# Row maximum over 48 keys per half block, and value rows spread to the block diagonal by ScalarE

## The diff under test

- The partition order of queries changes from (head, 32 queries) to (half of 16 queries, head, 16 queries), and that of the keys along the free axis likewise. A half block of 16 queries then finds the keys of its window in 48 adjacent ones per head (192 columns) instead of 64 (256 columns). The row scores are computed per half block, 32 x 64 pieces of the array, 8 instead of 4 a tile, each with its own mask matmul; the mask of the turned scores keeps its 4 matmuls, of 256 instead of 512 columns. VectorE's maximum reads 2 x 192 columns instead of 2 x 256.
- The transpose of q and k, the copy of the maxima and the queries in the turned scores take on the new order through their access patterns. The three parts of `qk` are now queries, previous keys, current keys.
- The values of a sequence are stored in 4 pieces and loaded in 2 of 32 KB to a compact tile `vraw`, and ScalarE writes them to the diagonal of `vext`, one activation per head with a per-partition scale `owner` of 1 or 0. Before, 4 loads of 32-byte pieces wrote `vext` directly.

```diff
@@ -19,10 +19,13 @@
 CH = P // WIN
+HALF = WIN // 2
 TPS = SEQ // P
...
 QF, KF = HEADS * HD, KV * HD
+SEG, NEAR = KV * HALF, 3 * KV * HALF
+A_Q, A_PREV, A_CUR = 0, P, 2 * P
 RF = QF + KF
@@ -53,12 +56,13 @@
 (L_TY, L_XN2, L_TX2, L_RT, L_RANK, L_SCAT) = (14, 19, 20, 20, 23, 28)
+L_VCUT = 9
 STEPS = NT + L_SCAT
...
 C_FIRST = 36
-MEM = 8
+MEM = 5
 S_MOE = NT + L_PV
@@ -143,10 +147,10 @@
 def kernel_body(nc, x, w_proj, rope, gain, wo_self, wo_pair, mix_self, mix_pair, w_router,
-                w_gu, w_dn, ident_in, eyes_in, masks_in, selg_in, tri_in, region_in, cells_in, out):
+                w_gu, w_dn, ident_in, eyes_in, masks_in, selg_in, owner_in, tri_in, region_in, cells_in, out):
     xs_dram = nc.dram_tensor("expert_in", (BASE * P, DIM), F32, kind="Internal").ap()
     ys_dram = nc.dram_tensor("expert_out", (LIVE * P, DIM), F32, kind="Internal").ap()
-    v_dram = nc.dram_tensor("v_rows", (TOK, KF), F32, kind="Internal").ap()
+    v_dram = nc.dram_tensor("v_rows", (SEQS, KV, WIN, CH, TPS * HD), F32, kind="Internal").ap()
     xs_rows = xs_dram.rearrange("(r p) d -> r p d", p=P)
@@ -168,7 +172,7 @@
         ident = sb("ident", [P, P])
-        eyes, masks = sb("eyes", [P, P], BF16), sb("masks", [P, 3, 4 * P], BF16)
+        eyes, masks = sb("eyes", [P, P], BF16), sb("masks", [P, 2, 4 * P], BF16)
         selg, selr = sb("selg", [P, P]), sb("selr", [P, P], F32R)
@@ -185,7 +189,8 @@
         tq = sb("tq", [P, 4, QF + KV * (KF + HD)])
-        vtok, vext = sb("vtok", [P, 8, KF]), sb("vext", [P, 8, CH, VX])
+        vtok, vext = sb("vtok", [P, 2, KV, TPS, HD]), sb("vext", [P, 8, CH, VX])
+        vraw, owner = sb("vraw", [P, 2, CH, TPS, HD]), sb("owner", [P, KV])
         qk = sb("qk", [P, 8, 3 * P])
@@ -238,7 +243,8 @@
         x_in = [sem(f"x_in{n}") for n in range(4)]
-        v_saved, v_in = sem("v_saved"), sem("v_in")
+        v_saved, v_in = ([sem(name + str(n)) for n in range(2)] for name in ("v_saved", "v_in"))
+        v_cut = sem("v_cut")
         rt_chain, tb_chain = sem("rt_chain"), sem("tb_chain")
@@ -267,7 +273,7 @@
         for_rope = ((tab, rope), (gn, gain))
-        for_mask = ((eyes, eyes_in), (masks, masks_in), (selg, selg_in))
+        for_mask = ((eyes, eyes_in), (masks, masks_in), (selg, selg_in), (owner, owner_in))
         for_out = ((wos, wo_self), (wop, wo_pair), (mixs, mix_self), (mixp, mix_pair))
@@ -312,26 +318,27 @@
                 if q is not None:
                     sp.wait_ge(v_ok, (q + 1) * TPS)
-                    sp.dma_start(v_dram[q * SEQ:(q + 1) * SEQ, :].rearrange("(t p) f -> p t f", p=P),
-                                 vtok[:, q % 2 * TPS:(q % 2 + 1) * TPS, :]).then_inc(v_saved, 16)
+                    for c in range(CH):
+                        sp.dma_start(v_dram[q, :, :, c, :].rearrange("g k z -> k g z"),
+                                     vtok[c * WIN:(c + 1) * WIN, q % 2, :, :, :].rearrange("k g t d -> k g (t d)"))\
+                          .then_inc(v_saved[q % 2], 16)
+
+                q = group(s, L_XT + 2)
+                if q is not None:
+                    sp.wait_ge(v_saved[q % 2], (q // 2 + 1) * CH * 16)
+                    wait(sp, v_cut, (q - 1) * KV)
+                    for h in range(2):
+                        sp.dma_start(vraw[h * SEG:(h + 1) * SEG, q % 2, :, :, :],
+                                     v_dram[q, :, h * HALF:(h + 1) * HALF, :, :].rearrange("g k c z -> g k (c z)"))\
+                          .then_inc(v_in[q % 2], 16)
 
                 t = tile(s, L_TR)
...
                     r = t % 8
                     sp.wait_ge(tr_ok, t + 1)
-                    sp.dma_start(qk[WIN:P, r, 2 * P:3 * P], qk[0:P - WIN, r, P:2 * P]).then_inc(kp_in[r], 16)
+                    sp.dma_start(qk[WIN:P, r, A_PREV:A_PREV + P], qk[0:P - WIN, r, A_CUR:A_CUR + P]).then_inc(kp_in[r], 16)
                     if t % TPS:
-                        sp.dma_start(qk[0:WIN, r, 2 * P:3 * P], qk[P - WIN:P, r - 1, P:2 * P]).then_inc(kp_in[r], 16)
-
-                q = group(s, L_XT + 2)
-                if q is not None:
-                    sp.wait_ge(v_saved, (q + 1) * 16)
-                    wait(sp, pv_done, (q - 1) * TPS)
-                    src = v_dram[q * SEQ:(q + 1) * SEQ, :].rearrange("(t c k) f -> k t c f", c=CH, k=WIN)
-                    for g in range(KV):
-                        sp.dma_start(vext[g * WIN:(g + 1) * WIN, q % 2 * TPS:(q % 2 + 1) * TPS, :,
-                                          g * HD:(g + 1) * HD],
-                                     src[:, :, :, g * HD:(g + 1) * HD]).then_inc(v_in, 16)
+                        sp.dma_start(qk[0:WIN, r, A_PREV:A_PREV + P], qk[P - WIN:P, r - 1, A_CUR:A_CUR + P]).then_inc(kp_in[r], 16)
 
             load_x(0)
@@ -480,8 +487,9 @@
                     if t % TPS == 0:
-                        wait(act, v_saved, (t // TPS - 1) * 16)
-                    nc.scalar.copy(vtok[:, t % 8, :], pp[:, 2 * HF:PF]).then_inc(v_ok, 1)
+                        wait(act, v_saved[t // TPS % 2], t // TPS // 2 * CH * 16)
+                    nc.scalar.copy(vtok[:, t // TPS % 2, :, t % TPS, :],
+                                   pp[:, 2 * HF:PF].rearrange("p (g d) -> p g d", g=KV)).then_inc(v_ok, 1)
 
@@ -494,7 +502,19 @@
                 if t is not None:
                     act.wait_ge(tm_done, t + 1)
-                    nc.scalar.copy(stm[:, t % 4, :], tp[:, TX:TX + P]).then_inc(stm_ok, 1)
+                    nc.scalar.copy(stm[:, t % 4, :].rearrange("p (j h q) -> p h j q", h=2, q=HALF),
+                                   tp[:, TX:TX + P].rearrange("p (h j q) -> p h j q", h=2, q=HALF)).then_inc(stm_ok, 1)
+
+                q = group(s, L_VCUT)
+                if q is not None:
+                    act.wait_ge(v_in[q % 2], (q // 2 + 1) * 2 * 16)
+                    wait(act, pv_done, (q - 1) * TPS)
+                    for g in range(KV):
+                        cols = slice(g * HD, (g + 1) * HD)
+                        nc.scalar.activation(vext[:, q % 2 * TPS:(q % 2 + 1) * TPS, :, cols]
+                                             .rearrange("p t c d -> p c t d"),
+                                             vraw[:, q % 2, :, :, :], ACT.Identity,
+                                             scale=owner[:, g:g + 1]).then_inc(v_cut, 1)
 
                 q = group(s, 1)
@@ -584,7 +604,7 @@
                 pe.wait_ge(exp_ok, 2 * t + 2)
-                pe.wait_ge(v_in, (t // TPS + 1) * KV * 16)
+                pe.wait_ge(v_cut, (t // TPS + 1) * KV)
                 wait(pe, y_ok, t)
@@ -630,29 +650,35 @@
                     pe.wait_ge(stm_ok, b + 1)
                 rows = [slice(c * WIN, (c + 1) * WIN) for c in range(CH)]
-                lo, hi = 0 if a is not None else 2 * P, 4 * P if b is not None else 2 * P
-                for c in range(CH):
-                    form = 0
-                    if c == 0 and a is not None and a % TPS == 0:
-                        form = 1
-                    if c == 0 and b is not None and b % TPS == 0:
-                        form = 2
-                    last = nc.tensor.matmul(chb[:, c, lo:hi], eyes[rows[c], :], masks[rows[c], form, lo:hi],
-                                            start=True, stop=False, skip_group_check=True)
+                halves = [(c, h, slice(h * SEG, (h + 1) * SEG)) for c in range(CH) for h in range(2)]
+                if b is not None:
+                    for c in range(CH):
+                        form = 1 if c == 0 and b % TPS == 0 else 0
+                        last = nc.tensor.matmul(chb[:, c, 2 * P:4 * P], eyes[rows[c], :], masks[rows[c], form, 2 * P:4 * P],
+                                                start=True, stop=False, skip_group_check=True)
                 if a is not None:
-                    for c in range(CH):
-                        last = nc.tensor.matmul(chb[:, c, 0:2 * P], qk[rows[c], a % 8, 0:P], qk[rows[c], a % 8, P:3 * P],
-                                                start=False, stop=(b is None), skip_group_check=True)
+                    for c, h, own in halves:
+                        form = 1 if c == 0 and a % TPS == 0 else 0
+                        nc.tensor.matmul(chb[own, c, 0:NEAR], eyes[rows[c], own], masks[rows[c], form, h * SEG:h * SEG + NEAR],
+                                         start=(b is None), stop=False, tile_position=(c * WIN, h * SEG),
+                                         skip_group_check=True)
+                    for c, h, own in halves:
+                        at = A_PREV + h * SEG
+                        last = nc.tensor.matmul(chb[own, c, 0:NEAR], qk[rows[c], a % 8, A_Q + h * SEG:A_Q + (h + 1) * SEG],
+                                                qk[rows[c], a % 8, at:at + NEAR],
+                                                start=False, stop=(b is None), tile_position=(c * WIN, h * SEG),
+                                                skip_group_check=True)
                 if b is not None:
                     for c in range(CH):
...
```

(36 more changed lines are left out.)

## The program it belongs to

```python
x = x + attn(layernorm(x))            # 16 query heads, 4 key/value heads, head width 8
x = x + moe(layernorm(x))             # 8 experts of width 256, top 2, gates by softmax over near-ties

# attn
q, k = rotary(rms_norm(x @ Wq.T)), rotary(rms_norm(x @ Wk.T));  v = x @ Wv.T
q = q * q_gain
mask = (pos_q >= pos_k) & (pos_q - pos_k < 32)
scores = where(mask, q @ k.T / sqrt(8), finfo.min)    # each kv head serves 4 query heads
y = softmax(scores) @ v                               # each head, then pairs of heads mixed 2 x 2
out = y @ Wo.T
```

## Where the time went without the edit

| | before |
|---|---|
| median of 3 runs | 535.94 us (535.08 to 538.67) |
| the profiled execution's own time | 532.48 us |
| its span | 530.7 us |
| TensorE matmul busy | 470.7 us, 89% |
| VectorE busy | 416.8 us, 79% |
| ScalarE busy | 368.9 us, 70% |
| GpSimd busy | 346.4 us, 65% |
| DMA packets, all / under 512 B | 126,319 / 54,000 |
| row maximum, 128 reduces | 85.9 us, 679 ns each |

### Profiler output for the unedited kernel

The page is one execution under the profiler, slowest core; times in us unless marked ns, Lnnn a source line. Parts: engine busy times, 40 slices in busy tenths (PEclk is TensorE's granted clock), DMA queues, the critical chain, the costliest instruction groups (busy, mean ns, idle before and its releaser), DMA issues. The chain is left out here.

```text
span 530.7 us, 25619 instructions
## 1 busy us (share of the span) xinstructions
PE 470.7 (89%) x8607; PEld 418.5 (79%) x8607; DVE 416.8 (79%) x1702; ACT 368.9 (70%) x1170; POOL 346.4 (65%) x536
## 2 busy tenths in 40 slices
PE   3798889989899899989886798999999999999990
PEld 1476778777778777778665698999999989999990
DVE  5888899999999999999899554487866656666664
ACT  4476778777777777878655787777777667777760
POOL 3332334777878778878774756877756776674664
PEclk9999999999999999999899599999999999999995
DMA  8234333344333332222232333356655565665543
GB/s 247 58 88 88 79 74 81 93 108 98 91 62 81 75 64 56 62 57 60 57 83 65 96 97 118 104 146 166 161 155 156 146 170 163 177 174 144 163 126 105
DMA packets 126319, 58.31 MB, mean 110 GB/s; under 512 B 54000, under 2 KB 121712, under 8 KB 126192
## 3 DMA queue, kind: packets, MB, share of 16 engines
q1 hardware_dynamic: 117424, 38.99, 29.6%
q0 software_dynamic: 8192, 16.79, 11.5%
q10 hardware_dynamic: 576, 0.88, 0.5%
HBM read 28.11 MB, written 24.58 MB: 99 GB/s over the span
## 5 line engine op out<-in xcount | busy, mean ns | idle before, releaser
L1376 POOL DMA_INDIRECT ga<-expert_out,row_all x128 | 123.0, 961 | 57.9 <-issue 41.5
L741 PE MATMUL chb<-xbT,wcur 128*128 128x128 f32 x1144 | 154.5, 279 | 0.0
L1314 POOL DMA_INDIRECT expert_in<-xn,slot_r x128 | 127.0, 992 | 40.7 <-issue 27.3
L741 PEld LDWEIGHTS chb<-xbT,wcur 128*128 128x128 f32 x1144 | 142.5, 196 | 0.0
L436 ACT ACTIVATE pT<-chb 128x512 f32<-128x512 f32 x128 | 76.8, 600 | 64.1 <-PE chb L653 51.8
L1267 DVE TENSOR_TENSOR hT<-sil,chb 128x256 f32<-128x256 f32 x143 | 60.1, 420 | 72.8 <-ACT sil L526 71.5
L543 ACT COPY wcur<-wgu 128x512 f32 x143 | 90.0, 629 | 5.8 <-issue 5.4
L526 ACT ACTIVATE sil<-chb 128x256 f32<-128x256 f32 x143 | 55.0, 384 | 52.0 <-PE chb L741 48.4
L953 DVE TENSOR_REDUCE mx<-chb 128x8 f32<-128x512 f32 x128 | 85.9, 679 | 2.8 <-PE chb L653 2.3
L1340 POOL TENSOR_TENSOR tq<-t,rr 128x128 f32<-128x128 f32 x64 | 26.3, 410 | 65.1 <-issue 61.1
L599 PEld LDWEIGHTS pv<-vext,pT 128*32 128x32 f32 x3968 | 44.5, 110 | 22.8 <-issue 12.9
(11 more groups left out here) (141 smaller groups left out, 1010.9 us busy)
## 6 DMA issues: line engine op xcount, KB each, us to landing
xb<-expert_in SPq DMA_DIRECT2D x143, 64.0 KB
expert_out<-yb SPq DMA_DIRECT2D x71, 128.0 KB
xa<-x SPq DMA_DIRECT2D x16, 256.0 KB, 3.8
out<-oo SPq DMA_DIRECT2D x31, 128.0 KB
qk<-qk SPq DMA_DIRECT2D x64, 48.0 KB, 3.1
wgu<-w_gu SPq DMA_DIRECT2D x16, 128.0 KB
expert_in<-xn,slot_r POOLq DMA_INDIRECT x128
ga<-expert_out,row_all POOLq DMA_INDIRECT x128
```

The costliest lines, as they stand in the source:

```text
L741: last = nc.tensor.matmul(chb[:, b % 4, n * P:(n + 1) * P], wcur[:, b % 3, n * P:(n + 1) * P], xbT[:, b % 4, :], start=True, stop=True)
L1314: nc.gpsimd.indirect_dma_start(xs_dram, bass.IndirectOffsetOnAxis(ap=slot_r[:, q % 4, 2 * v + k:2 * v + k + 1], axis=0), xn2[:, t % 16, :] ...
L1376: nc.gpsimd.indirect_dma_start(ga[:, t % 8, j, :], None, ys_dram[0:blocks * P, :], bass.IndirectOffsetOnAxis(ap=row_all[:, t, j:j + 1], ax ...
```

## Timing with the edit

The kernel now needs 0.84% more time.

The kernel after takes 542.21 us (median of 30 runs, 536.05 to 549.85), the kernel before 537.29 us (30 runs, 532.21 to 542.28). The ratio is 1.0084 with a 95% interval of 1.0061 to 1.0108: slower by 0.84%, about 4.5 us. The profiled execution took 541.14 us, its span is 539.3 us.

What follows compares the result with a forecast made beforehand. VectorE was taken to bound the attention, busy 39.1 of 40 us. About 1.1 us gained less 0.9 lost left 0.2 us a group; over 16 groups, 3.2 us off 535.94 gave 532.7 us, range 521 to 544.

Steps and rivals of the forecast that it cites:

- VectorE as the bound, and a gain of 1.1 us in four steps: Attention: VectorE, 39.1 of 40 us busy, sets the pace; shorter row maximum saves 0.27 us a tile, about 1.1 a group.
- TensorE's 12 smaller masks and 8 smaller scores taken as even: Attention row scores: 4 mask matmuls become 12, 4 scores become 8; fewer columns against more instructions, taken as even.
- the other side: Attention: ScalarE's burst costs 1.4 us a group, not 0.9, and TensorE's extra instructions 0.1 us a step; 547.1 us.
- The relieved key copy: Attention: fewer, longer value load packets should relieve the key copy the masks wait for, 5.4 us in 150, 0.15 a step.
- The burst on ScalarE, 0.9 us in four steps: Attention: four added ScalarE operations, 1.1 to 2.0 us a group, partly in 0.54 us idle; delay the exponential and projection 0.9.

## Review

### Why the prediction was wrong

The forecast was 532.7 us, a little faster, from 17.6 us gained and 14.4 us lost; the kernel measured 542.2 us against 537.3, inside the range but on the other side. Its sum can be laid beside the experiments, all as ratios to the kernel before. With the narrow maximum and the new value loads, but with neither the smaller pieces nor the spread of the values by ScalarE, the kernel was at 0.9874: 6.7 us gained where 17.6 were forecast. With the spread added it was at 1.0023: 8.0 us lost where 14.4 were forecast. With the pieces added as well it was at 1.0084: 3.3 us lost where nothing was forecast. Two steps failed, the worth of the gain and the pieces put at nothing. The first error was the largest, 10.9 us, and the loss that the forecast had too large hid more than half of it. That the time fell inside the range is in part luck.

**VectorE as the bound, and a gain of 1.1 us in four steps.** The prediction took VectorE as what sets the pace of the attention, and counted all the time that the shorter maximum saves on it. The length of the reduce was right: 0.13 us less was forecast, and it fell from 678 to 543 ns. Its worth was not. VectorE was busy 98% of the stretch, and TensorE 94%; the forecast let the whole 0.27 us a step through, since TensorE's idle time was about as long. Measured, the narrow maximum alone in the kernel before gave 3.2 us of its 17, and in a kernel with neither of the change's costs 1.1%, some 6 us. TensorE's busy time in a mean step, 3.75 us of 4.12, stayed as it was (3.74 of 4.08), while VectorE's fell from 3.99 to 3.80 us. From 66 to 258 us in the kernel before, only 1.3 us of TensorE's idle time was a direct wait for VectorE. Behind the faster VectorE it waited for value loads, the key copy and ScalarE's copy `xyT`. In this loop an engine that is 98% busy beside another at 94% was a bound only for the small part that the other really waited for it.

**TensorE's 12 smaller masks and 8 smaller scores taken as even.** The prediction put the change from 4 mask matmuls and 4 scores to 12 and 8 on smaller pieces of the array at nothing, fewer columns against more instructions. Nothing in the rows supported "even". The block of the scores grew from 1.32 to 1.53 us in every step, though it streams fewer columns: 64 steps, 13 us of TensorE's work. With the spread left out, going back to the large pieces took the kernel from 1.0046 to 0.9874 of the kernel before, 9.2 us; with the spread in place, from 1.0084 to 1.0023, 3.3 us, which brings it back to level but not below. In each step, 0.28 us is idle time of the weight loads at the first 32 x 128 load behind the 32 x 64 pieces, partly made up by the shorter work around it. The Trainium skill, TensorEngine Tiling (Array Packing), Key Properties, says that changing the tiling mode, not just the tile, drains TensorE. The trace agrees: that idle time is 12.5 us in 45 times from 66 to 258 us, 0.28 each, and it is gone with the pieces; on the way into the small pieces the weight loads stood idle for another 5.5 us in 46 steps. The prediction's own case for the other side had 0.1 us a step for these instructions, and it came to twice that in TensorE's busy time; the 547.1 us of that case lay outside the stated range.

**The relieved key copy.** The prediction expected larger value loads to shorten the masks' wait for the key copy by up to 0.15 us a step, and did not enter it in its sum. The wait fell from 5.4 to 0.5 us in 150 us, and packets under 512 B from 54,000 to 21,248, but the one did not cause the other. With the same new loads and the large pieces the wait was 5.5 us again, and with the maximum over 512 values 2.8 us, while the old loads with the narrow maximum had 2.9 us. It was short only in the kernels with the small pieces (0.5 and 1.1 us; 0.8 us even with eight direct loads). That TensorE comes to the masks later there is the likely reason, but was not shown.

**The burst on ScalarE, 0.9 us in four steps.** The prediction let ScalarE's four extra activations delay the exponential and the projection behind it, by 0.9 us in each group of four steps. The mechanism was right, the term too large. The four activations take 409 ns each, but 1.29 us together since they overlap, and they run while TensorE still computes the scores; the exponential came 0.4 us late in the kernel after (0.7 us with the maximum over 512 values and the large pieces), not 0.9. With all of the change on the values but none on the scores the kernel was 0.92% slower, and with the four activations taken out of that it was level (0.9985): 5.7 us, 0.36 us in four steps. With the narrow maximum they cost 8.0 us, 0.50 in four steps, not 14.4. The Trainium skill, ScalarE: Activation LUTs, Rules for kernel authors, budgets about 0.3 us plus 0.83 ns an element for one activation. For 128 elements that would be an estimated 0.41 us, and the trace's 409 ns agrees; the sum of four would be 1.6 us and the trace has 1.29.

**The cause.** The change traded work of VectorE, of which 17 us were worth 3 to 6, for work of TensorE and ScalarE on the loop that sets the step. The extra pieces on TensorE (1.53 against 1.32 us a step) cost 9.2 us when they stand beside the narrow maximum alone, and ScalarE's spread 8.0 us; which of them is the larger is not shown. They overlap: with the narrow maximum the first alone leaves the kernel at 1.0046, the second alone at 1.0023, both at 1.0084, and with neither it is at 0.9874. The traces show how: the spread makes TensorE idle 0.11 us a step with the large pieces and 0.03 us with the small ones, which keep TensorE busy 0.2 us longer. How much of the last 0.4% is the spread's is within the measurement's uncertainty. In the two profiled executions 3.5 of the 4.9 us at the attention's last maxima were lost by the 17th tile, where TensorE ran at the slower pace for longer; how much of the measured 4.5 us that is stays open.

### What to carry to other kernels

Where two engines of a loop are both over 90% busy, price the change on both before pricing the gain on the first: count what it adds to the second in instructions and changes of piece shape, not in columns. Divide each engine's busy time by the number of steps: a saving on one engine can't bring the mean step below what the other needs, here 3.75 us of 4.12, and it gives less than that unless the other really waits for the first. Count from the trace which waits those are. Do not credit a shorter wait to a change until a kernel with only that change shows it. A layout that saves compute may forbid a cheap load: the half block order was tried with a spread of 1.29 us a sequence on ScalarE and with eight DMA issues that held the queue for 5.31 us, and both cost more than the order gained.

### What the runs showed that was not expected

TensorE ran at half its pace for longer at the start. The projection, 1.01 us for its two records, fell to 0.59 us from 25.63 us on in the kernel before and from some point past 31.05 us in the kernel after, the same values in the same order. Timeline of the kernel after:

```profile
25.71 1.01 PE L701 MATMUL pp<-wp,xyT 128*128 128x192 f32 x2 [0.48 <-ACT xyT L456]
31.05 1.01 PE L701 MATMUL pp<-wp,xyT 128*128 128x192 f32 x2
35.35 0.56 PE L701 MATMUL pp<-wp,xyT 128*128 128x192 f32 x2
```

The row of granted clock has 1.00 for both kernels in this stretch (24 to 34 us), so it does not show this; the lengths do, and their ratio is near that of the two levels, 1.2 and 2.4 GHz. By 36 us the kernel after is 3.0 us behind (its cast of the turned maxima of the fifth tile at 36.49 against 33.45), most of it from this: at the first maximum of the third tile, 24.9 against 24.8 us, the two were still level. The other traces bear it out. The kernel before with the narrow maximum, and the kernel after with the large pieces, had the quick projection at 26 us, and their fifth cast came 1.1 and 0.5 us behind that of the kernel before. Four kernels changed pace between 28 and 31 us (the values' part alone with and without the spread, the kernel after without the spread, and the kernel after with neither spread nor pieces), and theirs came 1.5 to 1.7 us behind. Whether that moment moves from execution to execution was not tried, so how much of the 4.5 us it is stays open.

Eight DMA issues of 8 KB held the issuing queue for 5.31 us. Seven of them took 0.45 to 0.53 us each, where the kernel before has 0.50 us for the middle one of its 64 value loads, and one took 1.73 us; so it is their number that cost. The granted clock of the kernel with these eight loads also fell to 0.88 of full speed in the attention, where TensorE had new idle times of up to 3.1 us before the first value products of a sequence.
